# Attention scores from two scaled fp16 parts instead of three bf16 parts, with even and odd heads in the two 64-row halves of TensorE's array

## The diff under test

Queries and keys are multiplied by two powers of two (made on the chip from a bound on the projected values) and split into two fp16 parts instead of three bf16 parts; a head has 3 slots of 16 rows, 48 in all, and two more rows for the maximum in pass two. Even heads lie in partitions 0 to 63 of the stacks, odd heads in 64 to 127, and the matmuls of an even and an odd head are issued in turn, to two PSUM banks; a pair of banks is now filled by one step. On the diagonal of pass one, two more matmuls per bank add a large negative number above the diagonal, so VectorE uses the plain reduction everywhere, one for all heads of a bank. With scores up to 256 wide a bank holds two heads (before, 128-wide scores came four to a bank). The scales need squares of the weights on ScalarE, a few small operations on GpSimd and VectorE and one matmul, all ahead of the first transposes or beside them; the scaling of the query weights on GpSimd falls away.

```diff
-QPART = (0, 1, 2, 0, 1, 0)
-KPART = (0, 0, 0, 1, 1, 2)
...
+QPART = (0, 0, 1)
+KPART = (0, 1, 0)
 SLOTS = len(QPART)
-QRUNS = ((0, 3), (3, 2), (5, 1))
 STACK = SLOTS * DH
-SHIFT = 3
+SHIFT = 2
+HALF = P // 2
+PAIRS = H // 2
+GP = HG // 2
...
 def packed(w):
-    n = max(1, min(HG, CH // w))
-    return [tuple(range(h, h + n)) for h in range(0, HG, n)]
+    if w <= CH // 2:
+        return [((0, 2), (1, 3))]
+    return [((0,), (1,)), ((2,), (3,))]
...
+        elif (item < len(items) and (len(s1_read) < N1 - 1 or s1_read[1 - N1] <= now)
+              and all(stacks[u][STAGES[n][2]] <= now for u in range(STAGES[n][0] // CT + 1))):
+            for _, i in items[item:item + 2]:
+                t, half, heads, w, _ = ITEMS[n][i]
+                steps.append(("max", n, i))
+                now += len(heads) * w / 4000
+                free["DVE"] = max(free["DVE"], now + 0.1) + len(heads) * w / 960 + 0.08
+                s1_read.append(free["DVE"] + 0.05)
+            item += 2
...
                 def write_part(n, u, part):
-                    made = (s_high, s_middle, s_low)[part][n]
-                    if n == "q":
-                        sp.wait_ge(made, 2 * u + 2)
-                        sp.dma_start(q_dram[u, part].rearrange("c p t -> p c t"), parts["q"][:, u, part])\
+                    made = (s_high, s_low)[part][n]
+                    kept, which = (q_dram, QPART) if n == "q" else (k_dram, KPART)
+                    held = [s for s in range(SLOTS) if which[s] == part]
+                    step = held[1] - held[0] if len(held) > 1 else 1
+                    for c in range(2):
+                        sp.wait_ge(made, 2 * u + c + 1)
+                        sp.dma_start(kept[u, held[0]:held[-1] + 1:step, c].rearrange("s p t -> p s t"),
+                                     parts[n][:, u, part, c].unsqueeze(1).to_broadcast([P, len(held), CH]))\
                           .then_inc(s_written[u], 16)
-                    else:
-                        s0, number = KPART.index(part), KPART.count(part)
-                        for c in range(2):
-                            sp.wait_ge(made, 2 * u + c + 1)
-                            sp.dma_start(k_dram[u, s0:s0 + number, c].rearrange("s p t -> p s t"),
-                                         parts["k"][:, u, part, c].unsqueeze(1).to_broadcast([P, number, CH]))\
-                              .then_inc(s_written[u], 16)
                 def load_stacks(u, g):
-                    heads = slice(g * HG, (g + 1) * HG)
+                    pairs = slice(g * GP, (g + 1) * GP)
                     sp.wait_ge(s_written[u], WRITTEN)
-                    sp.dma_start(k_st[0:STACK, heads, tokens(u)],
-                                 k_dram[u].rearrange("s c (r h) t -> (s c r) h t", h=H)[:, heads, :])\
-                      .then_inc(s_stack[u][g], 16)
-                    for s0, number in QRUNS:
-                        sp.dma_start(q_st[s0 * DH:(s0 + number) * DH, heads, tokens(u)],
-                                     q_dram[u, 0:number].rearrange("s c (r h) t -> (s c r) h t", h=H)[:, heads, :])\
-                          .then_inc(s_stack[u][g], 16)
+                    for odd in range(2):
+                        rows_of = slice(odd * HALF, odd * HALF + STACK)
+                        for stack, kept in ((k_st, k_dram), (q_st, q_dram)):
+                            sp.dma_start(stack[rows_of, pairs, tokens(u)],
+                                         kept[u].rearrange("s c (r h o) t -> o (s c r) h t", h=PAIRS, o=2)[odd, :, pairs, :])\
+                              .then_inc(s_stack[u][g], 16)
...
@@ -500,9 +521,11 @@
                         n = step[1]
                         t0, t1, g = STAGES[n]
                         sp.wait_ge(s_mwrite[n], 16)
-                        sp.dma_start(q_st[STACK:STACK + SHIFT, g * HG:(g + 1) * HG, t0 * P:t1 * P],
-                                     m_dram[n, 0:SHIFT * HG * (t1 - t0)]
-                                     .rearrange("(s h t) n -> s h (t n)", s=SHIFT, h=HG)).then_inc(s_mload[n], 16)
+                        for odd in range(2):
+                            sp.dma_start(q_st[odd * HALF + STACK:odd * HALF + STACK + SHIFT, g * GP:(g + 1) * GP, t0 * P:t1 * P],
+                                         m_dram[n, 0:SHIFT * HG * (t1 - t0)]
+                                         .rearrange("(s h o t) n -> o s h (t n)", s=SHIFT, h=GP, o=2)[odd])\
+                              .then_inc(s_mload[n], 16)
...
+                def low_part(n, u):
+                    scaled = late_k if n == "k" else rot["q"]
                     for c in range(2):
                         pool.wait_ge(s_high[n], 2 * u + c + 1)
-                        if u:
-                            pool.wait_ge(s_middle[n], 2 * (u - 1) + c + 1)
-                            pool.wait_ge(s_low[n], 2 * (u - 1) + c + 1)
-                        pool.tensor_tensor(rest[n][:, c, :], rot[n][:, c, :], parts[n][:, u, 0, c], ALU.subtract)\
-                            .then_inc(s_rest[n], 1)
-                def low_part(n, u):
-                    for c in range(2):
-                        pool.wait_ge(s_middle[n], 2 * u + c + 1)
-                        pool.wait_ge(s_rest[n], 2 * u + c + 1)
-                        pool.tensor_tensor(parts[n][:, u, 2, c], rest[n][:, c, :], parts[n][:, u, 1, c], ALU.subtract)\
+                        pool.tensor_tensor(parts[n][:, u, 1, c], scaled[:, c, :], parts[n][:, u, 0, c], ALU.subtract)\
                             .then_inc(s_low[n], 1)
...
+                pool.wait_ge(s_squares, 2 * KC)
+                for n in range(2):
+                    link(pool.tensor_tensor(bound_part[:, n, 0:KC], row_sum[:, n, :], g_square[:, :], ALU.mult))
+                pool.tensor_scalar(bound_part[:, :, 0:KC], bound_part[:, :, 0:KC], float(D), 1.0, ALU.mult, ALU.mult)\
+                    .then_inc(s_boundpart, 1)
+                pool.wait_ge(s_bound, 1)
+                pool.tensor_tensor(root[:, :], bound[:, :], quarter[:, :], ALU.pow).then_inc(s_root, 1)
...
+                link(pool.memset(mask[0:HALF], 0.0))
+                pool.affine_select(out=mask[0:HALF, 0], in_=mask[0:HALF, 0], compare_op=ALU.not_equal, fill=SELECT,
+                                   base=0, pattern=[[HALF, 2], [-1, P]], channel_multiplier=1).then_inc(s_mask, 1)
+                pool.affine_select(out=mask[0:HALF, 1], in_=mask[0:HALF, 1], compare_op=ALU.is_ge, fill=MASKED,
+                                   base=0, pattern=[[HALF, 2], [-1, P]], channel_multiplier=1).then_inc(s_mask, 1)
...
+                def low_part(n):
+                    sigma = scale[:, 0:1] if n == "q" else scale[:, 1:2]
+                    for c in range(2):
+                        dve.wait_ge(s_rot[n], c + 1)
+                        dve.wait_ge(s_high[n], c + 1)
+                        dve.scalar_tensor_tensor(out=parts[n][:, 0, 1, c], in0=rot[n][:, c, :], scalar=sigma,
+                                                 in1=parts[n][:, 0, 0, c], op0=ALU.mult, op1=ALU.subtract)\
+                           .then_inc(s_low[n], 1)
+                def sum_bounds():
+                    dve.wait_ge(s_boundsum, 1)
+                    dve.tensor_reduce(bound[:, :], banks[S2_BANKS[2]][:, 0:2 * (2 * KC + 1)].rearrange("p (n j) -> p n j", n=2),
+                                      AX.X, ALU.add).then_inc(s_bound, 1)
+                def finish_scales():
+                    dve.wait_ge(s_root, 1)
+                    dve.scalar_tensor_tensor(out=ratio[:, :], in0=root[:, 0:1], scalar=DH ** -0.25, in1=root[:, 1:2],
+                                             op0=ALU.mult, op1=ALU.mult).then_inc(s_scalestep, 1)
+                    dve.wait_ge(s_scalestep, 1)
+                    dve.tensor_scalar(scale[:, 0:1].bitcast(I32), ratio[:, :].bitcast(I32), EXPONENT_MASK, None,
+                                      ALU.bitwise_and).then_inc(s_scalestep, 1)
+                    dve.wait_ge(s_scalestep, 2)
+                    dve.reciprocal(ratio[:, :], scale[:, 0:1]).then_inc(s_scalestep, 1)
+                    dve.wait_ge(s_scalestep, 3)
+                    dve.tensor_scalar(scale[:, 1:2], ratio[:, :], DH ** -0.5, 1.0, ALU.mult, ALU.mult).then_inc(s_scale, 1)
...
-                        for k, h in enumerate(heads):
-                            at = h * (t1 - t0) + t - t0
-                            dst = mx[:, n % 2, half, at:at + 1]
-                            scores = bank[:, k * w:(k + 1) * w]
-                            if diagonal:
-                                ins = dve.tensor_tensor_reduce(junk[:, slot, k * w:(k + 1) * w], scores, causal[:, CH - w:],
-                                                               1.0, LOWEST, ALU.add, ALU.max, dst)
-                            else:
-                                ins = dve.tensor_reduce(dst, scores, AX.X, ALU.max)
-                        ins.then_inc(s1_read[slot], 1)
```

(167 more changed lines are left out.)

101 lines of the change are left out of this document (41 added, 60 removed).

## The computation

```python
# x: (8, 1024, 256); 16 heads of 16; all float32
xn = layernorm(x) * ln_gamma + ln_beta
q, k, v = heads(xn @ Wq + bq), heads(xn @ Wk + bk), heads(xn @ Wv + bv)
q, k = apply_rope(q), apply_rope(k)
scores = einsum('bhid,bhjd->bhij', q, k) / sqrt(16)
scores = scores * mask + (1 - mask) * -1e9          # causal
out = einsum('bhij,bhjd->bhid', softmax(scores), v)
a = layernorm(x + (x + out @ Wo + bo))
a_prev = a shifted by one token
xr, xk = mu_r * a + (1 - mu_r) * a_prev, mu_k * a + (1 - mu_k) * a_prev
ffn = sigmoid(xr @ W_r.T) * (square(relu(xk @ W_k.T)) @ W_v.T)
result = layernorm(a + ffn)
```

## Where the time went without the edit

| | before |
|---|---|
| time, median of 3 runs (lowest to highest) | 239.14 us (238.52 to 241.14) |
| the profiled execution: its time is its span, slowest core | 238.1 us (the 8 cores: 230.1 to 238.1) |
| PE busy | 204.2 us (86%) |
| DVE busy | 173.7 us (73%) |
| ACT busy | 111.3 us (47%) |
| POOL busy | 70.1 us (29%) |
| chain that ended last, by engine | PE 54%, DVE 25%, DMA 9%, issue 5% |
| the largest waits of DVE, by what ended them | PE bank L1047: 14.2 us (line 731), 5.6 us (line 734) |
| the longest DMA on the chain | max_rows<-mturn, 9.55 us from 67.75 us |

### Its profile

The page is one execution under the profiler, slowest core; times in us unless marked ns, Lnnn a source line. Parts: engine busy times, 40 slices in busy tenths (PEclk is TensorE's granted clock), DMA queues, the critical chain, the costliest instruction groups (busy, mean ns, idle before and its releaser), DMA issues.

```text
span 238.1 us, 4422 instructions; the slowest of 8 cores (230.1 to 238.1 us)
## 1 busy us (share of the span) xinstructions
PE 204.2 (86%) x1454; PEld 113.4 (48%) x1454; DVE 173.7 (73%) x548; ACT 111.3 (47%) x218; POOL 70.1 (29%) x100
## 2 busy tenths in 40 slices
PE   7499881997798499799999999999999999979680
PEld 7454431662223155344454456445545666457660
DVE  0675998489968379998998888997887704544833
ACT  2030752153153266383675545666566587633120
POOL 2360629638024135623410202420120302302102
PEclk9857996599659689999999999999999999999677
DMA  5991568997299900000000000000000010100011
GB/s 151 291 199 37 188 211 169 194 216 260 90 176 180 180 8 5 3 5 2 1 5 3 3 0 6 0 3 2 0 5 0 5 45 0 48 0 3 0 44 44
DMA packets 17183, 16.58 MB, mean 70 GB/s; under 512 B 1816, under 2 KB 16649, under 8 KB 17161
## 3 DMA queue, kind: packets, MB, share of 16 engines
q1 hardware_dynamic: 17161, 16.30, 29.0%
HBM read 10.33 MB, written 5.87 MB: 68 GB/s over the span
## 4 chain that ended last, share of the span: by engine, by line
PE 54%; DVE 25%; DMA 9%; issue 5%; ACT 2%; SPq 2%; POOL 2%; POOLq 0%; DVEq 0%; ACTq 0%
PE bank L1097 12%; PE bank L1075 11%; PE bank L1047 10%; PE bank L986 10%; DVE junk L731 5%; DMA max_rows<-mturn 5%; DVE mx L734 4%; PE bank L1144 4%; PE bank L978 2%; DMA x_sb<-in_x 2%; DVE stats L639 2%; DVE mulc L663 1%; DVE rot_k L670 1%; DVE muls L663 1%; DMA q_stack<-max_rows 1%
## 5 line engine op out<-in xcount | busy, mean ns | idle before, releaser
L914 ACT ACTIVATE probs<-bank 128x512 f32<-128x512 f32 (+1 forms) x148 | 76.3, 592 | 43.6 <-PE bank L1075 43.0
L731 DVE CUSTOM_DVE_ANT_0 junk<-bank,causal 128x128 bf16<-128x128 f32 (+3 forms) x128 | 56.3, 485 | 14.6 <-PE bank L1047 14.2
L1047 PE MATMUL bank<-k_stack,q_stack 96*128 96x512 bf16 (+3 forms) x192 | 55.6, 353 | 2.8 <-DVE mx L731 1.6
L1075 PE MATMUL bank<-q_stack,k_stack 99*128 99x256 bf16 (+3 forms) x288 | 50.3, 284 | 4.3 <-DMA q_stack<-max_rows 3.2
L608 POOL TENSOR_SCALAR_AFFINE_SELECT probs<-probs 128x512 f32<-128x512 f32 x32 | 20.4, 645 | 90.4 <-ACT probs L914 90.4
L1097 PE MATMUL bank<-probs,v_padded 128*32 128x256 f32 (+2 forms) x640 | 45.7, 373 | 1.4 <-POOL probs L608 1.1
L734 DVE TENSOR_REDUCE mx<-bank 128x1 f32<-128x512 f32 x64 | 41.5, 683 | 5.6 <-PE bank L1047 5.6
L1075 PEld LDWEIGHTS bank<-q_stack,k_stack 99*128 99x128 bf16 x288 | 24.0, 99 | 26.4 <-issue 10.4
L1047 PEld LDWEIGHTS bank<-k_stack,q_stack 96*128 96x128 bf16 x192 | 17.9, 103 | 28.8 <-issue 14.7
L1097 PEld LDWEIGHTS bank<-probs,v_padded 128*32 128x32 f32 x640 | 14.3, 109 | 19.7 <-issue 16.7
L986 PE MATMUL bank<-w_v,xnT 128*128 128x256 f32 x32 | 10.7, 465 | 6.8 <-ACT v_padded L876 5.2
(11 more groups left out here) (93 smaller groups left out, 247.9 us busy)
## 6 DMA issues: line engine op xcount, KB each, us to landing
k_stack<-k_parts SPq DMA_DIRECT2D x8, 384.0 KB, 7.5
k_parts<-parts_k SPq DMA_DIRECT2D x4, 384.0 KB, 7.1
q_parts<-parts_q SPq DMA_DIRECT2D x6, 256.0 KB, 2.3
q_stack<-q_parts SPq DMA_DIRECT2D x8, 192.0 KB, 7.7
x_sb<-in_x SPq DMA_DIRECT2D x2, 512.0 KB, 6.6
k_parts<-parts_k SPq DMA_DIRECT2D x4, 256.0 KB, 4.8
q_stack<-q_parts SPq DMA_DIRECT2D x8, 128.0 KB, 8.1
out<-zo SPq DMA_DIRECT2D x3, 256.0 KB, 2.2
```

Source lines behind the costliest of these rows:

```text
L731: ins = dve.tensor_tensor_reduce(junk[:, slot, k * w:(k + 1) * w], scores, causal[:, CH - w:], 1.0, LOWEST, ALU.add, ALU.max, dst)
L914: act.activation(probs[:, U % RING, heads[0]:heads[-1] + 1, 0:w], banks[S2_BANKS[i % N2]][:, 0:w * len(heads)] .rearrange("p (h t) -> p h ...
L1047: ins = pe.matmul(banks[S1_BANKS[slot]][:, k * w:(k + 1) * w], q_st[0:STACK, g * HG + h, t * P:(t + 1) * P], k_st[0:STACK, g * HG + h, hal ...
L1075: ins = pe.matmul(banks[S2_BANKS[i % N2]][:, k * w:(k + 1) * w], k_st[0:STACK + SHIFT, g * HG + h, j * P:(j + 1) * P], q_st[0:STACK + SHIF ...
```

## Forecast, written ahead of the run

It took TensorE and VectorE to bind from about 100 to 180 us, then TensorE alone, with DMA engines 97% busy from 42 to 60. Savings of 4, 15 and 5 us gave 239 - 24 = 215 us, range 203 to 231.

## Measured

Slower: a run takes 6.3% more time than it did.

The changed kernel took 255.49 us (254.99 to 256.63), the kernel before 239.95 us beside it: ratio 1.0633 (95% interval 1.0569 to 1.0697). The profiled execution spans 253.2 us on its slowest core, and the cores lie together at 250.2 to 253.2 us. All the main engines but ScalarE work less than before: TensorE (PE) 194.3 us instead of 204.2, VectorE (DVE) 162.1 instead of 173.7; ScalarE (ACT) has 113.4 instead of 111.3. So the 15 us are waiting, and not more work.

A forecast was written before the change was run, and what follows sets the result against it.

The forecast's parts named there:

- an earlier start: From 0 to 42 us: smaller stacks shorten the DMA-bound stretch, so pass one starts 4 us sooner.
- scores of two heads side by side: In both score passes on TensorE: if the two halves of rows run side by side, up to 29 us saved.
- the 15 us in pass one: To the end of pass one, VectorE paces with less work: about 15 us go there.
- less looking ahead: In pass one, pairs of banks out of three leave less looking ahead; no separate time was given for it.
- full clock: TensorE from about 100 to 180 us: busy 38 of 40 us from 100 on, at the full granted clock.
- 15 forecast: VectorE's work: accumulator reads, shorter masked operations and split of maxima save an estimated 15 us of 174.
- The price of a score: On TensorE, six 256-column scores take 0.60 us, so 0.10 us each.
- the 58 us for two passes: TensorE's time for both score passes, at about 29 us for a pass of 288 pieces of 256 columns.
- The mask matmuls on the diagonal: Added on TensorE in pass one: they give some 5 us of the saving back, leaving about 24 less.
- The 5 us at the end: From 180 to 215 us, after pass one, where TensorE alone binds: 5 us go there.
- The way to slower that was named: Row halves don't run side by side, masks cost TensorE 10 us, VectorE's saving is hidden: about 245 us; slower, chance 0.09.

## Afterwards

### Why the prediction was wrong

It forecast 215 us (203 to 231): 4 us from an earlier start, 15 us from pass one, which VectorE would pace with less work and TensorE would serve with scores of two heads side by side, and 5 us after pass one, where TensorE alone bound. The change made the kernel slower, 255.5 against 240 us.

**The step that failed is the 15 us in pass one.** In the profiled executions, 238.1 and 253.2 us long, pass one's scores started at 43.9 us and the last of them at 181.0 before, at 42.6 and 200.9 after. So this stretch took 158.3 us instead of 137.1, 21 us more where 15 less were forecast. The start gained 1.3 us, and what comes behind took 52.3 us instead of 57.1.

**The main cause: a step takes two of the three PSUM banks.** The prediction named it ("less looking ahead") and put its price at nothing. A step now fills the scores of an even and an odd head into two banks, and waits until both are free. Then only one bank is left to read while TensorE goes on, and TensorE's fixed order puts value and dense matmuls of 0.6 to 2 us between the pairs. So TensorE, VectorE and ScalarE take turns: TensorE's waits for banks of scores rose from 2.5 to 21.9 us between 42 and 215 us, and VectorE's idle time before the maxima from 20.2 to 42.1 us. Put into the kernel before as its only change, the pairing (with two heads to a bank, and the order that comes with it) made it slower by 4.6%, 251.2 against 239.9 us, with the clock and TensorE's work as before; taken out of the changed kernel, with the fp16 parts, the halves and the masks kept, it gave back 9.7 of 15.5 us. The Trainium skill, page "TensorEngine Tiling (Array Packing)", section "Gotcha 1: PSUM Pressure", says that different row tiles write to different PSUM banks; the pairing here does so, and the waits on banks are its price.

**The saving and the wait come together.** The halves do run side by side when an even and an odd head are issued in turn: the two score passes fell from 55.6 + 50.3 to 32.9 + 32.8 us of TensorE's busy time. With each bank a step of its own this went back to 53.4 + 46.4 us. So the 9.7 us are net of what the pairs save, and no kernel here had both the saving and three banks of looking ahead; the fastest, at 235.5 us, had single banks, all rows and no two scores side by side. Whether the forecast 215 us could be had with more banks stays open.

**A second loss, not foreseen: the clock.** The prediction took full clock over from the stretch after 100 us. With pass one cut to 48 rows in the kernel before, the same matmuls left TensorE of the slowest core busy 57 of 58 us at half clock from 42 to 100 us, and the kernel was slower by 7.4%. With single banks and the rows of both halves filled, the clock rose from 0.87 to 0.95 and the time fell from 245.8 to 235.5 us. In the changed kernel the clock from 60 to 100 us was 0.70 on the slowest core, against 0.79 before; what that cost it is not shown. The kernel with pairs and all rows had 0.94 and took 259.4 us, but it lost the scores side by side with it.

**Less work, but not on the path.** VectorE's work fell by 11.6 us (15 forecast), from 173.7 to 162.1, and its idle time rose by more. An engine with less work finishes earlier only as long as the others can keep it fed; here the change that saved the work took away the buffers that fed it.

**The price of a score was misread, and the masks were undersized.** Six scores in 0.60 us were taken as six over 256 columns; by the single instructions they are two over 256 columns and four over 128, and scores over 256 columns follow each other after 0.11 us. That 0.10 came out close was luck. Nor do the 58 us for two passes hold beyond such a burst: they kept TensorE busy 105.9 us. The mask matmuls on the diagonal, 5 us in the forecast, kept TensorE busy 15.9 us in pairs and 27.6 us with single banks. Leaving them out gave 1.9 us with the pairs, hardly clear of noise, and some 8 us without.

**The start gained 1 us instead of 4**, although the hardware queue moved 11.55 MB instead of 16.30: the chain now begins with 8.28 us of waiting for the query weights, whose squares the scales need, TensorE waited 6.6 us for the bounds ahead of the first transposes, and VectorE 5.1 us for their sum. **The 5 us at the end came** (52.3 instead of 57.1 us behind pass one), but not as forecast: TensorE no longer bound there, busy 27.4 of 34 us from 201 to 235 us.

**The way to slower that was named** (halves that don't run side by side, 245 us) is not what happened.

What stays open: the pairing was tried with its own order of steps, and the run with single banks also put back the matmul rates of the order model, so the wait for two banks and the order are not told apart. The kernels over all rows have other score values and zeros between the halves, which may also bear on the clock, though the cut to 48 rows shows the same the other way, with the same pass two.

### What to carry to other kernels

When a change makes one step fill more buffers at once, count the buffers that are left for the readers, look for the longest step that the engine's order can put in between, and give the wait a price: here taking 2 of 3 banks cost 10 to 24 us, and 24 us less matmul work (40 us of scores less 16 of masks) did not make up for it. Save work on an engine only after looking at what the engine will wait for then. Before halving the rows of a matmul, look at the granted clock of the stretches where little else runs on TensorE.

### What the runs showed of the hardware

The granted clock fell when the same matmuls used fewer rows. In the kernel before, from 60 to 100 us, it was 0.79 to 0.88 on the eight cores with pass one over 96 rows, and 0.50 to 0.63 with pass one over 48; TensorE was busy 32.5 to 35.7 of 40 us in the first and 39.0 to 39.7 in the second. In the same stretch the fp16 kernel with single banks had 0.62 to 0.69 over 48 to 64 rows and 1.00 over 114 and 128 rows, busy 38.6 to 39.3 and 39.4 to 39.6 us.

Four scores over 256 columns, two in each half of the rows, took 0.39 us, as long as two over 99 rows. They did so only where an even and an odd head were issued in turn: 239 of 480 scores started within 0.03 us of the one before with pairs, 60 with single banks.
